# Three product buffers, the front's second half in another PSUM bank, and new slots in a fused audio-tower kernel

## The chip, the core and the metric

The kernel runs on one core of a Trainium2 chip. The metric is the time of one execution on the device in microseconds (us). A core has a matrix engine (TensorE, PE in the views; PEld is its weight load), three engines for element-wise work (VectorE or DVE, ScalarE or ACT, GpSimd or POOL) and SyncE (SP), which issues the transfers. Each engine runs its own program in order; engines wait for one another on semaphores. Matrix products land in PSUM banks, all else lies in SBUF.

## The reference

For 8 batches x of 375 frames the reference computes, with layer norms between:

- h: a linear map over 5 neighbouring frames, relu and a batch norm (371 tokens of 128 channels stay);
- a selective state-space layer, added to h: `xi, z` from a linear map, a causal convolution of 4 taps and silu on `xi`, then for 16 states and 256 channels the recurrence below, the sum over states, `+ xc * D`, `* silu(z)` and a linear map out;
- a layer of 8 experts of which each batch takes 2 (chosen from its mean token), added;
- an attention of one head without output map, added, where one row is left out;
- a layer of 8 experts where every expert takes a set of each batch's tokens, added.

```
h = exp(dt * A) * h + dt * B * u        # per token, 16 states x 256 channels
y = sum over states of h * C
```

## The kernel before

The work is cut into turns. Turn n (0 to 9) holds the scan of batch n, the *front* of batch n+1 (norm, convolution, silus, `B`, `C`, `dt`), the *experts* of batch n-1 and the *attention* with its router of batch n-2. Turns 8 and 9 have no scan; they hold parts 0 to 33 of the last layer's 64, and parts 34 to 63 follow them. Turn 7 has no front, but the first of the last layer's two choices of tokens.

A turn has 32 slots. The tables that end in `_AT` give for each step the slot at which it is put into its engine's program; `turn` walks the slots and each engine emits what stands at a slot. So a slot only orders the instructions of one engine; when they run is up to the semaphores.

The scan of a batch has 16 units of two states each (8 units for each half of the 256 channels), in 8 groups of two units:

- GpSimd makes the *drive* of a group, `dt*u*B` (`drive_group`, L699, two buffers): the drive of group g waits until the scans of group g-2 are done.
- ScalarE makes the *decay* `exp(dt*A)` of a unit (`decay_unit`, L838) into a ring of two units: the decay of unit u waits for `times_c` of unit u-2.
- VectorE runs the recurrence (`scan_unit`, L1082, two instructions for each unit), and multiplies by `C` (`times_c`, L1064) into a product buffer of the group. Scan units and `times_c` alternate in its program, one a slot, and all else of VectorE stands between them.
- GpSimd folds a group's four states into one with two additions (`add_group`, L708 and L710), and TensorE adds that to the y bank of PSUM with a product by the identity (`add_group`, L1391, a *sum* below). The first sum of each half comes behind a product by the diagonal of `D` (L1389). There are two product buffers: `times_c` of group g waits for the sum of group g-2.
- When four sums stand, VectorE multiplies the bank by `silu(z)` (`gate`, L1070); the gate of half 1 falls into the next turn.

The front takes, on TensorE, a mean (L1342), a variance (L1346), the two halves of the convolution (L1350, four products each), the two halves of z (L1355), `B` and `C` (L1375) and `dt` (L1380). The first half of the convolution and of z lies in the front's bank, the second in the a bank, which the experts' tiles use too. ScalarE reads them with silu (L796, L801), between two loads of function tables.

The experts' steps are the output map (`out`, L1417), `h1` (L1098), a norm (mean L1422, L1102, L1426, L1105), the choice of two experts on one row (L1110 to L1126; L1118 is a 1x1 product), the wide products `up` (L1443) with gelu (L879, eight in a row, between two table loads), and `down` (L1452, added at L1139). The attention's are a norm (mean L1466, L1147, square L888, variance L1470, xn L1150), q, k, v (L1473 to L1480), scores (L1496), exp (L909), the turning (L1504, L919), the product with v (L1510, added at L1189), another norm (center L1194, square L888, variance L1518) and the router (L1522 to L1528). The last layer's products are L1535 to L1555, its gelu is L950, and its gates are L938.

Of the kernel before, what the change touches and what calls it, by code (L numbers as in the profile page):

```python
# [10 lines left out]
ACT = mybir.ActivationFunctionType  # L11
# [3 lines left out]
P = 128  # L15
# [19 lines left out]
def audio_tower(nc, x_t, tok_w, vec_in, conv_w, w_in, w_x, w_dt, w_out, gate_w, gate_b, moe0, qkv_w,  # L35
# [24 lines left out]
    with ExitStack() as ctx:  # L60
# [103 lines left out]
        hid1_low_own = [sb(f"hid1_low_own{k}", [P, 2 * TE]) for k in range(2)]  # L164
# [6 lines left out]

        first_phase = ExitStack()
# [54 lines left out]
        weights_hi = sb("weights_hi", [P, 2 * E * 256])  # L227
        hi_areas = [sb(f"hid1_hi{k}", [P, 2 * TE])[:, :] for k in range(2)]
        sb("to_c_area", [P, 352])
# [54 lines left out]
        read_summed = signal("read_summed", NG, head=2)  # L284
# [59 lines left out]
        def grant(eng, s):  # L344
# [4 lines left out]
        DRIVE_AT = (27, 0, 5, 7, 8, 8, 14, 14)  # L349
        PAIRS_AT = (4, 7, 8, 9, 13, 19, 32, 36)  # L350
        SUM_AT = (9, 17, 21, 23, 26, 29, 36, 39)
        GATED_AT = (20, 38)
        PAIRS_END_AT = (7, 7, 8, 12, 13, 16, 25, 42)
        SUM_END_AT = (11, 14, 21, 26, 27, 29, 31, 35)
        GATED_END_AT = (20, 35)
        FRONT_AT = dict(mean=0, center=0, square=0, var=5, rs=1, norm=2, xi0=7, xi1=7, silu=8, z0=11, z1=11, silu1=8,
                        silu_z=8, bc=15, bc_copy=12, dt0=19, abs0=14, dt1=20, abs1=19, soft=19, dtu=20)
        EXPERTS_AT = dict(out=12, h1=10, mean=14, center=11, square=11, var=18, rs=13, norm=14, gate=20, top=15,
                          exp=16, pair=18, wcol=25, weigh=21, mix=23, up0=(27, 27, 28, 28), gelu0=(24, 25, 23, 23),
                          down0=25, add0=28, up1=(25, 28, 28, 28), gelu1=(25, 25, 24, 25), down1=29, add1=30)  # L360
        ATTENTION_AT = dict(mean3=0, center3=0, square3=0, var3=4, rs3=1, norm3=2, q=7, q_copy=2, k=4, k_copy=4, v=8,
# [1304 lines left out]
```

## Time and profile before

| | us |
|---|---|
| three runs | 772.51, 776.43, 777.83 |
| median | 776.43 |
| the profiled execution | 773.43 |
| its span, first to last instruction | 771.6 |

The mean clock granted to TensorE over the span is 0.885. The turns begin, by the first scan unit of each batch, at 51.9, 100.8, 160.2, 223.0, 284.5, 345.9, 407.9 and 468.9 us; the last scan ends at 534.8 us. A line such as `L1082` is a line of the kernel before; "<-" in a list of waits names the engine and line that ended the wait.

### The profile page before, as it was taken

Reading aid. Unit: us, or ns where it says so; the run is one execution under the profiler, and the core shown is the slowest. Engines: PE = TensorE matmul, PEld = TensorE weight load, DVE = VectorE, ACT = ScalarE, POOL = GpSimd, SP = SyncE. Lnnn points to the kernel's source line nnn. Section 1 sums busy time; section 2 is a strip of 40 time slices with the busy share of each in tenths; the row PEclk is TensorE's granted clock in tenths of the full one; section 3 lists DMA queues with packets and bytes.
Section 4 is the critical chain, followed back from the end, with each engine's and each line's share of the span. In section 5 each row is a group of like instructions: output and inputs, shape, how many; then the busy total and the mean of one; then the engine's idle time right before and its main releaser. Section 6 shows DMA issues by size and latency. Waiting matters only on the chain. (4 is left out here: it accounts for less than half of the span.)

```text
span 771.6 us, 7592 instructions
## 1 busy us (share of the span) xinstructions
PE 595.0 (77%) x2128; PEld 379.0 (49%) x2128; DVE 579.9 (75%) x990; ACT 505.0 (65%) x937; POOL 477.5 (62%) x338
## 2 busy tenths in 40 slices
PE   6657456787778688768778776678699988969998
PEld 3323122344444344434344443334286868869897
DVE  2328988699879969978978979989453466558986
ACT  2266546757767857876776784444466788687675
POOL 0048997877768886886786796853443544543343
PEclk9777558799989989998998997767889998999999
DMA  6052521710730640441361171003010000010000
GB/s 152 0 206 116 211 105 48 286 40 3 265 117 3 210 172 1 174 170 40 105 238 41 56 277 54 29 27 120 10 56 11 12 2 1 0 42 9 11 12 21
DMA packets 17607, 66.57 MB, mean 86 GB/s; under 512 B 2822, under 2 KB 6430, under 8 KB 17502
## 3 DMA queue, kind: packets, MB, share of 16 engines
q1 hardware_dynamic: 17278, 65.87, 24.8%
q8 instruction: 17, 0.28, 0.1%
q10 hardware_dynamic: 288, 0.23, 0.1%
q14 instruction: 24, 0.20, 0.1%
HBM read 62.38 MB, written 2.18 MB: 84 GB/s over the span
## 5 line engine op out<-in xcount | busy, mean ns | idle before, releaser
L1082 DVE TENSOR_TENSOR_SCAN psum<-psum,scan_area 128x371 f32<-128x371 f32 x256 | 223.8, 919 | 54.5 <-ACT psum L838 33.7
L699 POOL TENSOR_TENSOR scan_area<-carried,b_area 128x1484 f32<-128x1484 f32 x63 | 193.2, 3072 | 22.0 <-DVE psum L1082 21.3
L838 ACT ACTIVATE psum<-carried,neg_a 128x371 f32<-128x371 f32 x256 | 134.6, 562 | 53.5 <-DVE scan_area L1064 53.4
L708 POOL TENSOR_TENSOR scan_area<-scan_area 128x742 f32<-128x742 f32 x64 | 96.0, 1501 | 85.6 <-DVE scan_area L1064 85.4
L1064 DVE TENSOR_TENSOR scan_area<-psum,c_area 128x742 f32<-128x742 f32 x128 | 118.4, 925 | 13.4 <-PE psum L1391 10.9
L1256 DVE TENSOR_TENSOR hid_g<-hid,psum 128x742 f32<-128x742 f32 x64 | 59.2, 926 | 52.7 <-ACT hid L950 25.2
L1535 PE MATMUL psum<-x_parts,weights_hi 128*128 128x372 f32 x256 | 84.9, 367 | 6.6 <-ACT gates_hl L938 4.3
L950 ACT ACTIVATE hid<-psum,vecs 128x371 f32<-128x371 f32 x128 | 66.1, 569 | 29.6 <-PE psum L1535 29.2
L1391 PE MATMUL psum<-scan_area,ident 128*128 128x371 f32 x128 | 64.3, 590 | 22.7 <-POOL scan_area L710 22.6
L1443 PE MATMUL psum<-xn,expert 128*128 128x371 f32 x128 | 53.6, 544 | 16.3 <-ACT hid L879 15.2
L710 POOL TENSOR_TENSOR scan_area<-scan_area 128x371 f32<-128x371 f32 x64 | 62.3, 973 | 5.0
L955 ACT ACTIVATE hid_hi<-hid_g 128x742 fp32r<-128x742 f32 x64 | 52.7, 824 | 8.2 <-DVE hid_g L1256 8.2
L1535 PEld LDWEIGHTS psum<-x_parts,weights_hi 128*128 128x128 f32 x256 | 49.9, 199 | 11.6 <-DVE hid_g L1256 4.4
L753 POOL TENSOR_TENSOR hid_low_own<-hid_g,hid_hi 128x371 fp32r<-128x371 f32 x32 | 29.4, 942 | 38.2 <-ACT hid_hi L955 38.2
L1391 PEld LDWEIGHTS psum<-scan_area,ident 128*128 128x128 f32 x128 | 28.0, 231 | 45.8 <-POOL scan_area L710 30.3
L1350 PE MATMUL psum<-front_area,w_conv 128*128 128x371 f32 x128 | 46.6, 521 | 5.0 <-ACT front_area L789 5.0
L879 ACT ACTIVATE hid<-psum,expert 128x371 f32<-128x371 f32 x64 | 35.8, 570 | 18.4 <-PE psum L1443 17.2
L1443 PEld LDWEIGHTS psum<-xn,expert 128*128 128x128 f32 x128 | 24.5, 210 | 43.2 <-ACT hid L879 31.6
L1535 PE MATMUL psum<-hid_hi,weights_hi 128*128 128x372 f32 x128 | 44.1, 344 | 0.8 <-DVE hid_low_own L1269 0.8
L1535 PE MATMUL psum<-x_parts,weights_low 128*128 128x372 f32 x128 | 44.3, 346 | 0.0
L1452 PE MATMUL psum<-hid,expert 128*128 128x371 f32 x128 | 43.3, 480 | 0.6
L1535 PE MATMUL psum<-hid_hi,weights_low 128*128 128x372 f32 x128 | 43.0, 336 | 0.0
(222 smaller groups left out, 1183.8 us busy)
## 6 DMA issues: line engine op xcount, KB each, us to landing
b_area<-b_dram SPq DMA_DIRECT2D x32, 742.0 KB, 6.3
c_area<-c_dram SPq DMA_DIRECT2D x32, 742.0 KB, 4.3
expert<-moe SPq DMA_DIRECT2D x16, 514.5 KB, 3.7
weights_raw<-moe_w SPq DMA_DIRECT2D x4, 512.0 KB, 5.5
x_area<-xn SPq DMA_DIRECT2D x8, 185.5 KB, 2.1
out<-out_sb SPq DMA_DIRECT2D x8, 185.5 KB, 1.9
x_area<-x_t SPq DMA_DIRECT2D x1, 562.5 KB, 7.1
x_area<-x_t SPq DMA_DIRECT2D x1, 561.0 KB, 9.3
```

The source lines that it names most:

```text
L699: pool.tensor_tensor(drive[g % 2], dtu[i][:, half:half + 1, :].to_broadcast([P, GROUP, T]), b_rows[:, GROUP * states:GROUP * (states + 1), ...
L708: pool.tensor_tensor(r[:, 0:2, :], r[:, 0:2, :], r[:, 2:4, :], ALU.add).then_inc(pairs_added.sem, 1)
L710: pool.tensor_tensor(r[:, 0, :], r[:, 0, :], r[:, 1, :], ALU.add).then_inc(pairs_added.sem, 1)
L838: act.activation(ring[u % 2][:, k, 0:T], dt[i][:, half, :], ACT.Exp, scale=neg_a[:, at:at + 1])\
L950: ins = act.activation(hid1[e % 2][:, f, :], banks[:, f, 0:T], ACT.Gelu, bias=vec(k))
L955: act.activation(hid1_hi[e % HID].bitcast(F32R), hid1_g[e % 2], ACT.Copy)\
L1064: dve.tensor_tensor(read[u // 2 % 2][:, UNIT * (u % 2):UNIT * (u % 2 + 1), :], ring[u % 2][:, :, 0:T], c_rows[:, UNIT * states:UNIT * (sta ...
L1082: ins = dve.tensor_tensor_scan(h, h, drive[u // 2 % 2][:, UNIT * (u % 2) + k, :], 0.0, ALU.mult, ALU.add)
L1256: dve.tensor_tensor(hid1_g[e % 2], hid1[e % 2], gate_rows[:, 0:T].unsqueeze(1).to_broadcast([P, 2, T]), ALU.mult)\
L1391: mm(y_bank[:, 0:T], ident[:, :], read[g % 2][:, 0, :], start=False, stop=last)\
L1443: mm(place[:, 0:T], w[:, W1_AT + P * m:W1_AT + P * (m + 1)], xn2[:, :], start=True, stop=True).then_inc(a_mm.sem, 1)
L1535: ins = mm(out, w.bitcast(F32R), x.bitcast(F32R), start=(start and k == 0), stop=(stop and k == 2))
```

## The change

- There are three product buffers instead of two (`READS`), so `times_c` of group g waits for the sum of group g-3. The third lies in the scan's area; two tiles of the last layer (`hid1_low_own`), until now in memory of their own, are laid over the areas of the scan.
- The second halves of the front's convolution and z go to the y bank. The convolution's second half now waits for the gate of half 1 of the batch before the one that is scanned, and the first product of a batch's y (the diagonal's) waits until both z silus of the next batch have been read. `out` no longer waits for those silus.
- Every slot table has new numbers. Of these the diff shows two.

```diff
-        hid1_low_own = [sb(f"hid1_low_own{k}", [P, 2 * TE]) for k in range(2)]
...
+        READS = 3
...
-        scan_area = first_sb("scan_area", [P, 4, GROUP * T])
+        scan_area = first_sb("scan_area", [P, 2 + READS, GROUP * T])
         drive = [by_state(scan_area[:, i, :]) for i in range(2)]
-        read = [by_state(scan_area[:, 2 + i, :]) for i in range(2)]
+        read = [by_state(scan_area[:, 2 + i, :]) for i in range(READS)]
...
+        weights_hi = sb("weights_hi", [P, 2 * E * 256])
+        hi_areas = [sb(f"hid1_hi{k}", [P, 2 * TE])[:, :] for k in range(2)]
+        hid1_low_own = [sb(f"hid1_low_own{k}", [P, 2 * TE]) for k in range(2)]
+        sb("to_c_area", [P, 352 + (READS - 2) * GROUP * T - 4 * TE])
         low_areas = [a[:, :] for a in (hid1_low_front, hid1_low_b, *hid1_low_own)]
...
-        read_summed = signal("read_summed", NG, head=2)
+        read_summed = signal("read_summed", NG, head=READS)
...
-        DRIVE_AT = (27, 0, 5, 7, 8, 8, 14, 14)
+        DRIVE_AT = (18, 0, 2, 5, 8, 11, 16, 17)
...
-        SUM_AT = (9, 17, 21, 23, 26, 29, 36, 39)
+        SUM_AT = (13, 19, 20, 27, 27, 33, 33, 40)
...
+        def read_of(b, g):
+
+            return read[(NG * b + g) % READS]
...
-                    act.activation(xc[i][:, half, :], (f_bank, a_bank)[half][:, 0:T], ACT.Silu, bias=vec(CONV_B + half))\
+                    act.activation(xc[i][:, half, :], (f_bank, y_bank)[half][:, 0:T], ACT.Silu, bias=vec(CONV_B + half))\
...
-                    act.activation(zs[i][:, half, :], (f_bank, a_bank)[half][:, 0:T], ACT.Silu).then_inc(f_read.sem, 1)
+                    act.activation(zs[i][:, half, :], (f_bank, y_bank)[half][:, 0:T], ACT.Silu).then_inc(f_read.sem, 1)
...
                 if u % 2 == 0:
-                    wait(dve, read_summed, b, u // 2 - 1)
-                dve.tensor_tensor(read[u // 2 % 2][:, UNIT * (u % 2):UNIT * (u % 2 + 1), :], ring[u % 2][:, :, 0:T], c_rows[:, UNIT * states:UNIT * (states + 1), :],
+                    wait(dve, read_summed, b, u // 2 + 1 - READS)
+                dve.tensor_tensor(read_of(b, u // 2)[:, UNIT * (u % 2):UNIT * (u % 2 + 1), :], ring[u % 2][:, :, 0:T], c_rows[:, UNIT * states:UNIT * (states + 1), :],
...
                 yield FRONT_AT["xi1"]
-                if b >= 3:
-                    wait(pe, a_read[0], b - 2, 0)
-                conv(1, a_bank[:, 0:T])
+                if b >= 2:
+                    wait(pe, y_gated_ready, b - 2, 2)
+                conv(1, y_bank[:, 0:T])
...
-                gates(1, a_bank[:, 0:T])
+                gates(1, y_bank[:, 0:T])
...
                     wait(pe, y_gated_ready, b, half)
+                    if half == 0 and b + 1 < B:
+                        wait(pe, f_read, b + 1, F_Z + 2)
                     mm(y_bank[:, 0:T], diag_d[:, half, :], xc[i][:, half, :], start=True, stop=False)
                 wait(pe, pairs_added, b, 2 * g + 2)
-                mm(y_bank[:, 0:T], ident[:, :], read[g % 2][:, 0, :], start=False, stop=last)\
+                mm(y_bank[:, 0:T], ident[:, :], read_of(b, g)[:, 0, :], start=False, stop=last)\
...
                 wait(pe, y_gated_ready, b, 2)
-                if b + 2 < B:
-                    wait(pe, f_read, b + 2, F_Z + 2)
                 place = tile(A_OUT)
```

Three places of the order follow. The lines of the changed kernel lie some five to seven higher: L1342 is L1347 there, L1391 is L1398, L1350 is L1355, L1417 is L1422, L838 is L843, L888 is L893, L879 is L884, L1082 is L1087, L1064 is L1069, L1070 is L1075, L1194 is L1199, L699 is L704, L708 is L713.

TensorE at the start of turn 5, from the attention's mean on, before:

```order
L1466 MATMUL psum<-h2_0,mean_mat 128x371
L1342 MATMUL psum<-tok_y,mean_mat 128x371
L1391 MATMUL psum<-scan_area,ident 128x371
L1470 MATMUL psum<-a_square,mean_mat 128x371
L1346 MATMUL psum<-front_area,mean_mat 128x371
L1391 MATMUL psum<-scan_area,ident 128x371
L1473 MATMUL psum<-xn3,qkv_sb 128x384
L1476 MATMUL psum<-xn3,qkv_sb 128x371
```

and with the change:

```order
L1471 MATMUL psum<-h2_0,mean_mat 128x371
L1347 MATMUL psum<-tok_y,mean_mat 128x371
L1398 MATMUL psum<-scan_area,ident 128x371 x2
L1475 MATMUL psum<-a_square,mean_mat 128x371
L1351 MATMUL psum<-front_area,mean_mat 128x371
L1478 MATMUL psum<-xn3,qkv_sb 128x384
L1398 MATMUL psum<-scan_area,ident 128x371
L1481 MATMUL psum<-xn3,qkv_sb 128x371
```

The sum of group 5 of batch 4 has moved here from the end of turn 4, where it stood between the two `down`s: two sums now stand ahead of the attention's variance (`a_square`), where one stood. The sum of group 7 stands between q and k.

TensorE from the convolution to the sum of group 0, in the same turn, before:

```order
L1350 MATMUL psum<-front_area,w_conv 128x371 x8
L1480 MATMUL psum<-qkv_sb,xn3 128x128 x3
L1389 MATMUL psum<-carried,diag_d 128x371
L1391 MATMUL psum<-scan_area,ident 128x371
L1355 MATMUL psum<-front_area,w_in_sb 128x371 x2
L1496 MATMUL psum<-k_t,q_t 128x371
L1417 MATMUL psum<-y_gated,w_out_sb 128x371 x2
L1422 MATMUL psum<-h1,mean_mat 128x371
L1375 MATMUL psum<-carried,w_bc 128x371 x2
```

and with the change:

```order
L1355 MATMUL psum<-front_area,w_conv 128x371 x4
L1485 MATMUL psum<-qkv_sb,xn3 128x128 x3
L1355 MATMUL psum<-front_area,w_conv 128x371 x4
L1422 MATMUL psum<-y_gated,w_out_sb 128x371 x2
L1360 MATMUL psum<-front_area,w_in_sb 128x371 x2
L1501 MATMUL psum<-k_t,q_t 128x371
L1427 MATMUL psum<-h1,mean_mat 128x371
L1380 MATMUL psum<-carried,w_bc 128x371 x2
L1396 MATMUL psum<-carried,diag_d 128x371
L1398 MATMUL psum<-scan_area,ident 128x371
```

The eight convolution products are cut into two fours, `out` (`y_gated,w_out_sb`) has moved ahead of z, and the diagonal's product with the first sum has moved from ahead of z (`w_in_sb`) to behind the pair for `B` and `C` (`w_bc`).

VectorE in turn 4, from scan unit 10 to unit 13, before:

```order
L1082 SCALAR_TENSOR_TENSOR psum<-psum,scan_area 128x371 x2
L1189 TENSOR_TENSOR tok_y<-h2_1,psum 128x371
L1070 TENSOR_TENSOR y_gated<-carried,psum 128x371
L1064 TENSOR_TENSOR scan_area<-psum,c_area 128x742
L1194 TENSOR_TENSOR a_centered<-tok_y,psum 128x371
L1130 COPY w_col<-psum 128x2
L1082 SCALAR_TENSOR_TENSOR psum<-psum,scan_area 128x371 x2
L1064 TENSOR_TENSOR scan_area<-psum,c_area 128x742
L1082 SCALAR_TENSOR_TENSOR psum<-psum,scan_area 128x371 x2
L1064 TENSOR_TENSOR scan_area<-psum,c_area 128x742
L1082 SCALAR_TENSOR_TENSOR psum<-psum,scan_area 128x371 x2
```

and with the change:

```order
L1087 SCALAR_TENSOR_TENSOR psum<-psum,scan_area 128x371 x2
L1069 TENSOR_TENSOR scan_area<-psum,c_area 128x742
L1194 TENSOR_TENSOR tok_y<-h2_1,psum 128x371
L1135 COPY w_col<-psum 128x2
L1087 SCALAR_TENSOR_TENSOR psum<-psum,scan_area 128x371 x2
L1069 TENSOR_TENSOR scan_area<-psum,c_area 128x742
L1199 TENSOR_TENSOR a_centered<-tok_y,psum 128x371
L1075 TENSOR_TENSOR y_gated<-carried,psum 128x371
L1087 SCALAR_TENSOR_TENSOR psum<-psum,scan_area 128x371 x2
L1069 TENSOR_TENSOR scan_area<-psum,c_area 128x742
L1087 SCALAR_TENSOR_TENSOR psum<-psum,scan_area 128x371 x2
```

The gate of half 0 (`y_gated`) and the router norm's center (`a_centered`) have moved from ahead of the `times_c` of unit 11 to behind it.

ScalarE in the same turn, around the gelus, before:

```order
L838 ACTIVATE psum<-carried,neg_a 128x371 x4
L888 ACTIVATE a_square<-a_centered 128x371
L867 ACTIVATE b2_mix<-expert1,w_col 128x1
L870 ACTIVATE b2_mix<-expert0,b2_mix,w_col 128x1
L873 ACTIVATE h2_1<-h1,b2_mix 128x371
L838 ACTIVATE psum<-carried,neg_a 128x371 x2
L879 ACT_TABLE_LOAD
L879 ACTIVATE hid0<-psum,expert0 128x371 x4
L879 ACTIVATE hid0<-psum,expert1 128x371 x4
L881 ACT_TABLE_LOAD
L838 ACTIVATE psum<-carried,neg_a 128x371 x4
```

and with the change:

```order
L872 ACTIVATE b2_mix<-expert1,w_col 128x1
L875 ACTIVATE b2_mix<-expert0,b2_mix,w_col 128x1
L878 ACTIVATE h2_1<-h1,b2_mix 128x371
L843 ACTIVATE psum<-carried,neg_a 128x371 x4
L893 ACTIVATE a_square<-a_centered 128x371
L884 ACT_TABLE_LOAD
L884 ACTIVATE hid0<-psum,expert0 128x371 x4
L884 ACTIVATE hid0<-psum,expert1 128x371 x4
L886 ACT_TABLE_LOAD
L843 ACTIVATE psum<-carried,neg_a 128x371 x4
```

The square (`a_square`) has moved from ahead of the decay of unit 13 to between that decay and the table load of the gelus.

Two more moves of the same tables have no rows here. On GpSimd, in every turn, the drive of group 4 stands ahead of the additions of group 2, that of group 2 ahead of those of group 0, and the preparation of the next batch (L675, L678 and its first drive) ahead of the additions of group 5. On ScalarE two table loads fewer are in turns 8 and 9 (one at L923, one at L950).

## Rows read from the trace of the kernel before

**Rows 1.** Page, busy time: us, share of the span, instructions.

```profile
PE 595.0 (77%) x2128; PEld 379.0 (49%) x2128; DVE 579.9 (75%) x990; ACT 505.0 (65%) x937; POOL 477.5 (62%) x338
```

**Rows 2.** Busy time by stretch: turns 0 and 4 (start:end, length, each engine, clock).

```profile
51.90:100.80 48.90, 25.16 (x48) 11.72 (x48) 43.17 (x52) 27.16 (x49) 45.29 (x26) 0.60 0.55 201
...
284.50:345.90 61.40, 48.14 (x153) 25.87 (x153) 52.42 (x89) 44.46 (x89) 46.92 (x27) 0.94 0.34 121
```

**Rows 3.** Waits of VectorE, turn 4: line, releaser, total us, times, longest.

```profile
DVE psum L1082 <- ACT psum L838: 5.1, 1, 5.1
...
DVE scan_area L1064 <- PE psum L1391: 0.8, 1, 0.8
...
DVE h L1098 <- PE psum L1417: 0.7, 1, 0.7
...
DVE e_centered L1102 <- PE psum L1422: 0.2, 1, 0.2
...
DVE s_max L1175 <- PE psum L1496: 0.2, 1, 0.2
```

**Rows 4.** Timeline of ScalarE, turn 4: start, duration, instruction, idle before it.

```profile
328.01 1.06 ACT L838 ACTIVATE psum<-carried,neg_a 128x371 f32<-128x371 f32 x2 [0.30 <-DVE scan_area L1064]
...
329.09 1.28 ACT L879 ACT_TABLE_LOAD   x1
...
337.62 2.06 ACT L838 ACTIVATE psum<-carried,neg_a 128x371 f32<-128x371 f32 x4
```

**Rows 5.** Timeline of VectorE, turn 4: a gate product and its successor.

```profile
297.69 0.53 DVE L1070 TENSOR_TENSOR y_gated<-carried,psum 128x371 f32<-128x371 f32 x1
298.13 0.92 DVE L1064 TENSOR_TENSOR scan_area<-psum,c_area 128x742 f32<-128x742 f32 x1
```

**Rows 6.** Timeline of ScalarE, turn 4: the square.

```profile
325.96 0.50 ACT L888 ACTIVATE a_square<-a_centered 128x371 f32<-128x371 f32 x1
```

**Rows 7.** Timeline of TensorE, start of turn 5.

```profile
349.09 1.45 PE L1391 MATMUL psum<-scan_area,ident 128*128 128x371 f32 x2
350.33 1.18 PE L1470 MATMUL psum<-a_square,mean_mat 128*128 128x371 f32 x2
```

**Rows 8.** Waits of VectorE, turn 0.

```profile
DVE scan_area L1064 <- PE psum L1391: 2.7, 3, 2.0
DVE psum L1082 <- POOL scan_area L699: 1.6, 3, 0.9
```

**Rows 9.** Waits of VectorE, turn 1.

```profile
DVE scan_area L1064 <- PE psum L1391: 3.4, 2, 2.1
...
DVE h L1098 <- PE psum L1417: 0.9, 1, 0.9
```

**Rows 10.** Waits of VectorE, turn 7.

```profile
DVE psum L1082 <- ACT psum L838: 1.8, 2, 1.4
DVE tok_y L1189 <- PE psum L1510: 1.5, 1, 1.5
```

**Rows 11.** Waits of TensorE, 534.8 to 700 us.

```profile
PE psum L1496 <- ACT probs L909: 5.7, 3, 2.6
PE psum L1535 <- ACT gates_hl L938: 4.3, 1, 4.3
```

**Rows 12.** Timeline of ScalarE, turn 4: the two z silus.

```profile
303.01 1.10 ACT L801 ACTIVATE carried<-psum 128x371 f32<-128x371 f32 x2 [0.52 <-PE psum L1355]
```

**Rows 13.** Timeline of TensorE, turn 4: the pair for B and C.

```profile
307.06 1.41 PE L1375 MATMUL psum<-carried,w_bc 128*128 128x371 f32 x4
```

**Rows 14.** Timeline of VectorE, turn 4: scan unit 6.

```profile
307.79 1.75 DVE L1082 TENSOR_TENSOR_SCAN psum<-psum,scan_area 128x371 f32<-128x371 f32 x2
```

**Rows 15.** Timeline of VectorE, turn 1: the 1x1 product.

```profile
129.52 1.88 DVE L1118 TENSOR_TENSOR gate_tmp<-top_v 1x1 f32<-1x1 f32 x1
```

**Rows 16.** Timeline of GpSimd, turn 1: two drives in a row.

```profile
125.26 6.13 POOL L699 TENSOR_TENSOR scan_area<-carried,b_area 128x1484 f32<-128x1484 f32 x2
```

**Rows 17.** The 1x1 product by line: count, shortest, median, longest ns.

```profile
L1118 DVE TENSOR_TENSOR gate_tmp<-top_v x8: 128/518/1884, 129.5 to 557.4; 1x1 f32<-1x1 f32 x8
```

More of the change, by code:

```diff
@@ L358, in audio_tower @@
[L358 to L361, printed above, removed]
-                            v_copy=8, low=8, lowest=8, score=(12, 16, 20), top=(10, 12, 14), exp=(9, 13, 15),
-                            scale=15, diag=15, turn=(21, 21, 21), turned=(15, 17, 14), attn=23, add=20, mean4=23,
-                            center4=21, square4=23, var4=27, rs4=29, norm4=29, router=30, top4=30, exp4=28, prob4=30,
-                            gates=30, gates_copy=30)
@@ L366, in audio_tower @@
-        EXPERTS_END_AT = dict(out=3, h1=5, mean=8, center=6, square=8, var=12, rs=13, norm=10, gate=16, top=14,
-                              exp=16, pair=17, wcol=16, weigh=17, mix=18, up0=(18, 19, 20, 21),
-                              gelu0=(16, 19, 19, 22), down0=26, add0=26, up1=(22, 22, 25, 25), gelu1=(17, 22, 23, 25),
-                              down1=30, add1=30)
-        ATTENTION_END_AT = dict(mean3=2, center3=0, square3=6, var3=3, rs3=8, norm3=3, q=6, q_copy=8, k=12, k_copy=8,
-                                v=12, v_copy=8, low=25, lowest=13, score=(13, 16, 15), top=(3, 13, 12),
-                                exp=(16, 16, 16), scale=17, diag=17, turn=(17, 18, 19), turned=(18, 18, 19), attn=20,
-                                add=19, mean4=22, center4=24, square4=24, var4=26, rs4=26, norm4=25, router=30,
-                                top4=27, exp4=27, prob4=27, gates=31, gates_copy=26)
@@ new lines, in audio_tower @@
+        ATTENTION_AT = dict(mean3=0, center3=0, square3=0, var3=3, rs3=1, norm3=2, q=6, q_copy=3, k=8, k_copy=5, v=9,
+                            v_copy=8, low=11, lowest=9, score=(12, 14, 18), top=(10, 12, 14), exp=(10, 12, 15),
+                            scale=15, diag=13, turn=(23, 23, 23), turned=(15, 18, 18), attn=23, add=21, mean4=24,
+                            center4=23, square4=24, var4=27, rs4=29, norm4=29, router=31, top4=30, exp4=29, prob4=30,
+                            gates=31, gates_copy=31)
@@ new lines, in audio_tower @@
+        EXPERTS_END_AT = dict(out=4, h1=8, mean=10, center=8, square=9, var=13, rs=12, norm=10, gate=15, top=13,
+                              exp=16, pair=16, wcol=17, weigh=17, mix=18, up0=(18, 19, 20, 21),
+                              gelu0=(18, 20, 20, 21), down0=27, add0=25, up1=(17, 26, 23, 23), gelu1=(20, 20, 22, 23),
+                              down1=28, add1=28)
+        ATTENTION_END_AT = dict(mean3=0, center3=1, square3=5, var3=4, rs3=9, norm3=5, q=8, q_copy=9, k=12, k_copy=9,
+                                v=12, v_copy=9, low=20, lowest=28, score=(15, 15, 15), top=(9, 9, 10),
+                                exp=(15, 16, 14), scale=11, diag=15, turn=(16, 18, 16), turned=(17, 18, 16), attn=20,
+                                add=22, mean4=22, center4=22, square4=22, var4=27, rs4=27, norm4=23, router=28,
+                                top4=28, exp4=29, prob4=28, gates=30, gates_copy=30)
```

40 lines of the change are left out of this document (20 added, 20 removed).

## The prediction

> **What bounds the kernel.** I went from the busy times to the stretches by turn, then to VectorE's waits in each, then to the timelines around the longest. No engine is full over the span: TensorE 77%, VectorE 75%, ScalarE 65%, GpSimd 62% [rows 1]. By turn it is clearer. In turn 4, which stands for turns 3 to 6, VectorE is busy 52.4 of 61.4 us; in turn 0 GpSimd is, with 45.3 of 48.9 [rows 2]. So a steady turn has 9 us in which VectorE stands still, and its list of waits says for whom: 5.1 us once for a decay of ScalarE, 0.8 for a sum (the buffer that `times_c` wants back), 0.7 for `out`, 0.2 each for two smaller products of TensorE [rows 3].
>
> The 5.1 us are a hole ahead of scan unit 14. ScalarE runs the decay of unit 13 at 328.01, then loads a table at 329.09, does the eight gelus, loads the other table and has the next decay only at 337.62 [rows 4]. The decay of unit 13 itself could start only when `times_c` of unit 11 was done. So a steady turn is a ring of two pieces: VectorE from scan 14 around to the next turn's `times_c` 11, and from there ScalarE with decay 13 and the gelu block, 8.5 us (337.62 - 329.09), which VectorE can fill only up to `times_c` 13. Time that is saved on the first piece shortens the turn; time moved out of it into the hole does so too; time put on ScalarE between the two lengthens it. The change moves some of each.
>
> **Turns 3 to 6, each.** Off the first piece:
> - The wait for `out`, 0.7 us. `out` needs only the gated y of the batch before, and now stands ahead of z. With it go the two waits of 0.2 us that hang on the tiles behind it. I take 1.1 us, between 0 (another product is then the late one) and 1.1 [rows 3].
> - The gate of half 0 and the center go behind `times_c` 11. A gate takes 0.44 us of VectorE's time start to start (298.13 - 297.69) [rows 5]; the center is the same shape. That is 0.9 us, covered by the hole, which with 5.1 us has room. Were the hole gone, they would cost 0.9 again.
>
> Against it:
> - The square now lies between decay 13 and the gelu's table load: 0.5 us on ScalarE's piece [rows 6].
> - Two sums instead of one stand ahead of the attention's variance, in a stretch where TensorE is slow: a sum starts 1.24 us before what follows it (350.33 - 349.09) [rows 7], where two of the same size elsewhere take 1.41 together [rows 13]. The normalised tokens then come up to 1.24 us later to VectorE. Part of that VectorE spends on other work, so I put 0.3 us there; bounds 0 and 1.24.
> - The 0.8 us for the sum that `times_c` 0 waits for. The third buffer asks for an older sum, but that sum now stands where the newer one stood, right behind the front's mean. I leave the wait as it is; bounds 0 to 0.8 gained.
>
> Sum: -1.1 - 0.9 + 0.5 + 0.3 = -1.2 us, four times -4.8. Turn 2 has the same ring without the first two waits in full; I put -0.7.
>
> **Turns 0 and 1.** In turn 0 `times_c` waits 2.7 us for sums, 2.0 of it at once, and a scan waits for drives 1.6 us, 0.9 at once [rows 8]. With a third buffer the 2.0 go. Drives come earlier in GpSimd's program and the next batch's first drive ahead of the last additions: the 0.9 go. -2.9. In turn 1 the two waits for sums of 3.4 us shrink to about 0.8, what the first of them leaves in a steady turn [rows 3, 9], and the 0.9 for `out` halves: -3.0. But the last additions now stand behind that drive, one drive's length (3.07 us, half of 6.13) [rows 16], and the front's norm and the gate of half 1 stand behind their sums: I put 2.0 back, between 0 and 3.07. Turns 0 and 1: -3.9.
>
> **Turn 7.** Of the 1.8 us for decays 1.4 go, since that decay stands ahead of the copies of the turned scores; the 1.5 for the attention's product go, with rounds of the choice put ahead of the addition [rows 10]. Two sums at the slow pace ahead of the variance cost 1.2 here [rows 7], as VectorE has less to put there. -1.7.
>
> **Behind the scans.** The count of products stays. What TensorE waits for is scores' exp, 5.7 us in three waits, and the second choice's gates, 4.3 us at once [rows 11]. The second choice's last rounds now stand up to four slots earlier and a score a part of the last layer later: I take 2 us of each. The router and an expert's down product stand ahead of part 7 of the last layer now and wait there for a norm: +1.5. Nothing behind part 34 moves. -2.5, between +1.5 (only the new wait) and -8.5 (both old ones gone).
>
> Two table loads fewer are 1.28 us each by [rows 4], on ScalarE where it isn't the bound: nothing. The Trainium skill ("ScalarE: Activation LUTs", section "What ACT_TABLE_LOAD costs") puts a drain of 1.38 us beside each load. Here the decay before a load ends at 329.07 and the load begins at 329.09 [rows 4], so no drain shows, and by the rule the two would be 5.3 us, still on ScalarE.
>
> **Sum.** -4.8 - 0.7 - 3.9 - 1.7 - 2.5 = -13.6 us against the profiled execution's 773.4: 759.8. That execution is 3.0 below the median of the three runs (776.4). Since it is one of a spread of 5 us, I put the forecast at 760.
>
> **Rivals.**
> - *The gain falls into the hole* (13%). If the gelu block starts no earlier, because what ScalarE has ahead of it is late, shorter VectorE work only widens the 5.1 us. Against it: decay 13 waited for `times_c` 11 and not the reverse (the 0.30 us of idle time in [rows 4]). Then the steady turns and turn 2 give +0.5 each at worst for the square: 773.4 - 3.9 - 1.7 - 2.5 + 2.5 = 768, and without the tail's gain 770.
> - *The 1x1 product of the experts' choice is held by a drive* (6%). In turn 1 it lasts 1.88 us and ends at 131.40, as two drives end (125.26 + 6.13 = 131.39); its median is 0.52 and its shortest 0.13 [rows 15 to 17]. The drives move. If one starts just ahead of it, VectorE stands for up to a whole drive, 3.07 us instead of 0.52, in seven turns: +17.9, 778. Against it: the drive that it meets follows scan 7, as it does now. The Trainium skill ("SBUF — State Buffer", section "Who interferes with whom") says that a VectorE instruction with two SBUF inputs and a GpSimd one that reads SBUF share a port which the first to come holds to its end; rows 15 and 16 agree.
> - *The y bank is held too long* (7%), the one on the slow side. The diagonal's product, and with it all sums of a batch, now waits for both z silus and stands behind B and C; three buffers let `times_c` run to unit 5 without it, and unit 6 needs sum 0. The z silus end at 304.11 [rows 12]; the pair for B and C starts two products in 1.25 us or so [rows 13], the diagonal and the sum as many again: sum 0 at about 306.7. Scan 6, ahead of `times_c` 6, starts at 307.79 [rows 14] and, 1.4 earlier, would end near 308.1. That leaves 1.4 us. If TensorE's pace there is that of [rows 7], the four take 5 us and VectorE waits 1.0 in each of seven turns: 767. From 3.4 us behind my reckoning on (2 us of wait in seven turns) the whole gain is gone; at turn 1's 3.4 us of waiting for sums [rows 9] it is 760 + 24 = 784. TensorE is at 0.94 of its clock over turn 4, but at 0.60 over turn 0 [rows 2], so it is likely only early.
> - *The tail turns worse* (10%): its new wait without its gains, 764.
>
> **Numbers.** The forecast has 64%. Within its bounds, steady turns by 1 us each either way and the tail from -8.5 to +1.5, it reaches from 751 to 768; the first rival adds up to 771. Beyond that lie the two slow rivals in their worse halves, and a few per cent below. So 751 to 771. A measurement can tell about 1%, 7.8 us, from no change: 768.7 and 784.2 are the bounds. Faster: forecast nearly all (0.62), tail (0.09), mild y bank (0.03): 0.74. Same: the first rival and the rest of the mild cases, 0.19. Slower: 0.07.
>
> **What would show it.** In the changed trace's turn 4: no wait of `h1` for `out`; the hole still 4 to 5.5 us; a turn of 60.2 us instead of 61.4; a new short wait of the normalised tokens for the variance's exp; `times_c` 6 without a wait (against the y bank). In turn 0, no wait of 2 us of `times_c`. The 1x1 product near 0.5 us. The prediction is wrong if the hole grows by what the other waits lose, or if a gelu block lasts other than 8.5 us.

## The result

The changed kernel takes 769.9 us (median), the kernel before, timed alternately with it, 775.1. The ratio is 0.9942, with a 95% interval of 0.9916 to 0.9967. So the change is 0.6% faster. The forecast was 760, within 751 to 771. The time lies at the upper end of the range and the gain is a third of the one forecast. That it lies within the range is luck: by the bounds of its terms the prediction reached to 768, and the last 3 us were put there for a rival that did not happen.

The two profiled executions compare by stretch as follows (us; a turn from the first scan unit of its batch to that of the next):

| | before | after | difference | forecast |
|---|---|---|---|---|
| ahead of the first scan | 51.9 | 52.8 | +0.9 | 0 |
| turn 0 | 48.9 | 45.8 | -3.1 | -2.9 |
| turn 1 | 59.4 | 59.2 | -0.2 | -1.0 |
| turn 2 | 62.8 | 63.7 | +0.9 | -0.7 |
| turns 3 to 6 | 61.4, 61.4, 61.9, 61.0 | 61.3, 61.3, 61.8, 60.9 | -0.4 | -4.8 |
| turn 7 | 66.0 | 62.8 | -3.2 | -1.7 |
| behind the last scan | 236.8 | 237.5 | +0.7 | -2.5 |
| span | 771.6 | 767.1 | -4.5 | -13.6 |

The page's busy times and the stretches of turns 0 and 4, columns as in [rows 1, 2]:

```profile
PE 598.0 (78%) x2128; PEld 382.3 (50%) x2128; DVE 579.3 (76%) x990; ACT 501.8 (65%) x935; POOL 477.5 (62%) x338
```

```profile
52.80:98.70 45.90, 21.96 (x46) 10.11 (x46) 43.17 (x52) 26.07 (x47) 44.20 (x24) 0.65 0.58 212
282.80:344.10 61.30, 49.34 (x153) 26.98 (x153) 52.49 (x90) 44.70 (x88) 46.96 (x27) 0.92 0.33 121
```

VectorE and GpSimd are as busy in turn 4 as in [rows 2], TensorE 1.2 us more, at a clock of 0.92 instead of 0.94.

The steady turns are where the forecast gain is missing. VectorE's waits in turn 4 of the changed kernel, columns as in [rows 3]:

```profile
DVE psum L1087 <- ACT psum L843: 4.6, 1, 4.6
DVE tok_y L1194 <- PE psum L1515: 1.1, 1, 1.1
DVE scan_area L1069 <- PE psum L1398: 0.8, 1, 0.8
...
DVE xn L1155 <- ACT psum L899: 0.6, 1, 0.6
```

Against [rows 3], the wait of `h1` for `out` is gone, and so is the one of `e_centered`. The hole ahead of scan unit 14 is 4.6 us instead of 5.1. The 0.8 us for the sum stayed. The normalised tokens (L1155) wait 0.6 us. All that was forecast. The second row was not: the addition of the attention (`tok_y`, L1194, which was L1189) waits 1.1 us for the attention's product, where it had waited for nothing. In turn 2 it waits 2.3 us:

```profile
DVE tok_y L1194 <- PE psum L1515: 2.3, 1, 2.3
```

This is TensorE in that stretch of turn 4: a small product of the experts' choice (L1429 before, L1434 after), the second `dt` product, the three turnings of the scores (L1504 before, L1509 after) and the attention's product (L1510, L1515). Columns as in [rows 7]. Before:

```profile
313.84 0.20 PE L1429 MATMUL psum<-gate_w_sb,pooled 128*1 128x8 f32 x2 [2.04 <-DVE xn L1105]
313.97 0.89 PE L1380 MATMUL psum<-front_area,w_dt_sb 128*128 128x371 f32 x2
314.69 0.79 PE L1391 MATMUL psum<-scan_area,ident 128*128 128x371 f32 x2
315.98 0.94 PE L1504 MATMUL psum<-diag,probs 128*128 128x128 f32 x6 [0.50 <-ACT diag L914]
317.50 0.94 PE L1504 MATMUL psum<-diag,probs 128*128 128x128 f32 x6 [0.58 <-ACT probs_t L919]
319.01 0.91 PE L1504 MATMUL psum<-diag,probs 128*115 128x128 f32 x6 [0.58 <-ACT probs_t L919]
319.76 0.79 PE L1391 MATMUL psum<-scan_area,ident 128*128 128x371 f32 x2
320.51 2.14 PE L1510 MATMUL psum<-probs_t,v_sb 128*128 128x371 f32 x6
```

After:

```profile
311.07 0.19 PE L1434 MATMUL psum<-gate_w_sb,pooled 128*1 128x8 f32 x2 [0.79 <-DVE xn L1110]
311.20 0.89 PE L1385 MATMUL psum<-front_area,w_dt_sb 128*128 128x371 f32 x2
313.21 0.94 PE L1509 MATMUL psum<-diag,probs 128*128 128x128 f32 x6 [1.13 <-ACT diag L919]
314.73 0.94 PE L1509 MATMUL psum<-diag,probs 128*128 128x128 f32 x6 [0.58 <-ACT probs_t L924]
317.32 0.91 PE L1509 MATMUL psum<-diag,probs 128*115 128x128 f32 x6 [1.65 <-ACT probs_t L924]
318.81 3.55 PE L1515 MATMUL psum<-probs_t,v_sb 128*128 128x371 f32 x6 [0.58 <-ACT probs_t L924]
```

Two things are to be seen. The two sums that lay on either side of the turnings (L1391 at 314.69 and 319.76) are no longer there, and TensorE stands idle 1.13 us ahead of the first turning and 1.65 ahead of the third, where it stood 0.50 and 0.58. And the attention's product takes 3.55 us instead of 2.14. The granted clock of the stretch says why it takes longer (start:end, length, busy time of TensorE, its weight load, VectorE, ScalarE, GpSimd, then the clock):

```profile
315.90:322.70 6.80, 5.50 (x26) 3.49 (x26) 6.70 (x11) 4.78 (x12) 3.60 (x3) 1.00 0.73 248
```

```profile
313.20:322.40 9.20, 6.37 (x25) 3.81 (x25) 7.97 (x13) 7.08 (x14) 5.91 (x5) 0.84 0.77 277
```

Before, TensorE has its full clock of 2.4 GHz there (1.00). After, it has 0.84 over a stretch whose turnings last what they lasted before, so most of the product at its end ran at the lower level of 1.2 GHz. In turns 2 to 6 of the changed kernel the product took 4.08, 3.66, 3.55, 3.56 and 3.46 us; before, 2.14 in all five. The longest idle time of the two listings is one of before, though: 2.04 us ahead of the small product (313.84), where it is 0.79 after.

The 1.65 us ahead of the third turning come from ScalarE, which copies each turned block out of PSUM:

```profile
314.19 0.49 ACT L924 ACTIVATE probs_t<-psum 128x384 f32<-128x384 f32 x1 [1.02 <-PE psum L1509]
...
315.79 1.07 ACT L843 ACTIVATE psum<-carried,neg_a 128x371 f32<-128x371 f32 x2
316.80 0.47 ACT L924 ACTIVATE probs_t<-psum 128x384 f32<-128x384 f32 x1
```

The decay of unit 10 (315.79) now stands ahead of the second copy. It could start only when the `times_c` of unit 8 was done, and the copy follows it.

### The profile page after: what moved, and what is told of

Read it like the earlier page. It is cut to its first block and busy times, and to the rows that moved or that the text cites. A ratio compares the mean times of both kernels' runs of the same rounds, so it can differ in the third digit from the quotient of the medians.

```text
span 767.1 us, 7595 instructions
## 1 busy us (share of the span) xinstructions
PE 598.0 (78%) x2128; PEld 382.3 (50%) x2128; DVE 579.3 (76%) x990; ACT 501.8 (65%) x935; POOL 477.5 (62%) x338
## 5 line engine op out<-in xcount | busy, mean ns | idle before, releaser
L1087 DVE TENSOR_TENSOR_SCAN psum<-psum,scan_area 128x371 f32<-128x371 f32 x256 | 223.9, 919 | 50.1 <-ACT psum L843 29.9
L704 POOL TENSOR_TENSOR scan_area<-carried,b_area 128x1484 f32<-128x1484 f32 x63 | 193.2, 3074 | 47.4 <-DVE psum L1087 46.9
L843 ACT ACTIVATE psum<-carried,neg_a 128x371 f32<-128x371 f32 x256 | 135.2, 563 | 48.5 <-DVE scan_area L1069 48.1
L713 POOL TENSOR_TENSOR scan_area<-scan_area 128x742 f32<-128x742 f32 x64 | 96.1, 1501 | 54.3 <-DVE scan_area L1069 54.3
L1069 DVE TENSOR_TENSOR scan_area<-psum,c_area 128x742 f32<-128x742 f32 x128 | 118.5, 926 | 7.1 <-PE psum L1398 4.7
L1261 DVE TENSOR_TENSOR hid_g<-hid,psum 128x742 f32<-128x742 f32 x64 | 59.3, 926 | 48.9 <-ACT hid L955 26.9
L1398 PE MATMUL psum<-scan_area,ident 128*128 128x371 f32 x128 | 63.6, 605 | 19.1 <-POOL scan_area L715 19.1
L1448 PE MATMUL psum<-xn,expert 128*128 128x371 f32 x128 | 52.0, 527 | 7.9 <-ACT hid L884 3.6
L960 ACT ACTIVATE hid_hi<-hid_g 128x742 fp32r<-128x742 f32 x64 | 52.7, 824 | 8.2 <-DVE hid_g L1261 8.2
L1398 PEld LDWEIGHTS psum<-scan_area,ident 128*128 128x128 f32 x128 | 29.9, 241 | 45.3 <-POOL scan_area L715 26.8
L1355 PE MATMUL psum<-front_area,w_conv 128*128 128x371 f32 x128 | 48.0, 526 | 5.0 <-ACT front_area L794 5.0
L884 ACT ACTIVATE hid<-psum,expert 128x371 f32<-128x371 f32 x64 | 35.7, 569 | 20.4 <-PE psum L1448 19.1
L680 POOL TENSOR_TENSOR carried<-carried,front_area 128x742 f32<-128x742 f32 (+1 forms) x9 | 13.2, 1464 | 45.7 <-ACT front_area L832 45.7
```

Of the source, the lines that this page charges most:

```text
L704: pool.tensor_tensor(drive[g % 2], dtu[i][:, half:half + 1, :].to_broadcast([P, GROUP, T]), b_rows[:, GROUP * states:GROUP * (states + 1), ...
L713: pool.tensor_tensor(r[:, 0:2, :], r[:, 0:2, :], r[:, 2:4, :], ALU.add).then_inc(pairs_added.sem, 1)
L843: act.activation(ring[u % 2][:, k, 0:T], dt[i][:, half, :], ACT.Exp, scale=neg_a[:, at:at + 1])\
L960: act.activation(hid1_hi[e % HID].bitcast(F32R), hid1_g[e % 2], ACT.Copy)\
L1069: dve.tensor_tensor(read_of(b, u // 2)[:, UNIT * (u % 2):UNIT * (u % 2 + 1), :], ring[u % 2][:, :, 0:T], c_rows[:, UNIT * states:UNIT * (s ...
L1087: ins = dve.tensor_tensor_scan(h, h, drive[u // 2 % 2][:, UNIT * (u % 2) + k, :], 0.0, ALU.mult, ALU.add)
```

## The experiments

Two theories explain the wait of 1.1 us. COPIES: the copy behind the decay makes the third turning late. CLOCK: TensorE falls to its lower clock in this stretch, because sums were taken out of it and it stands idle instead. The rival to both is that the wait is a mere place in the order and another would take it.

**The copies alone.** On the changed kernel, ScalarE's copies and the small exp of the choice go back to their order before:

```diff
-        EXPERTS_AT = dict(... exp=17, ...
+        EXPERTS_AT = dict(... exp=16, ...
-                            scale=15, diag=13, turn=(23, 23, 23), turned=(15, 18, 18), ...
+                            scale=15, diag=13, turn=(23, 23, 23), turned=(15, 17, 17), ...
```

> The changed kernel, but ScalarE's second and third copy of the turned scores stand ahead of the decay of unit 10 again (and the one-row exp right behind the decay of unit 9), as before the change; TensorE's order stays. In the changed kernel VectorE waits 1.1 us in a steady turn (2.3 in turn 2) for the attention's product, which is new. Theory COPIES (the decay put ahead of the copy delays the third turning by 1.1 us): the third turning starts 1.1 us earlier against scan unit 8, VectorE's wait for the attention's product falls to 0 to 0.2 us, turn 4 falls from 61.3 to about 60.2, the product itself still takes about 3.5 us, and the time falls by about 6 us (five turns by 1.1). Theory CLOCK (the product is late because TensorE runs it at the low clock, 3.55 us instead of 2.14, since sums that lay between the turnings moved away): the wait stays at 0.7 us or more and the turn at 61.

Measured: 768.3 us, ratio to the kernel before 0.9904 (0.9874 to 0.9934), 1.6 us below the changed kernel. Turns 2 to 6: 63.3, 60.9, 62.0, 61.4, 61.6. TensorE in turn 4:

```profile
310.02 0.94 PE L1509 MATMUL psum<-diag,probs 128*128 128x128 f32 x6 [1.13 <-ACT diag L919]
311.54 1.65 PE L1509 MATMUL psum<-diag,probs 128*128 128x128 f32 x6 [0.58 <-ACT probs_t L924]
313.77 1.63 PE L1509 MATMUL psum<-diag,probs 128*115 128x128 f32 x6 [0.58 <-ACT probs_t L924]
315.97 4.08 PE L1515 MATMUL psum<-probs_t,v_sb 128*128 128x371 f32 x6 [0.58 <-ACT probs_t L924]
```

The third turning comes at even steps (idle 0.58 each), as COPIES wanted. But the clock now falls already at the second turning, 1.65 us instead of 0.94, and the product takes 4.08. In turns 3 and 5 it took 2.14 and in turns 2, 4 and 6 4.08. So COPIES by itself doesn't explain the loss: with the copies back, the wait in turn 4 is still 0.9 us.

**Copies and TensorE's order.** Besides, the sums go back to where they lay, one ahead of the turnings and one behind:

```diff
-        SUM_AT = (13, 19, 20, 27, 27, 33, 33, 40)
+        SUM_AT = (13, 19, 21, 23, 27, 33, 33, 40)
-                            ... turn=(23, 23, 23), ...
+                            ... turn=(21, 21, 21), ...
```

> The kernel e1_copies, and besides TensorE's order around the turnings is that of before: the sum of group 2 behind the second dt product, the turnings, the sum of group 3, the attention's product. COPIES: nothing more is gained than in e1_copies (the wait is gone already), and the product may be fast or slow without effect. CLOCK: the product takes about 2.1 us again, the wait is gone only here, turn 4 about 60.2, and the time is about 6 us below the changed kernel.

Measured: 762.9 us, ratio 0.9846 (0.9781 to 0.9910). The product takes 2.14 us in all of turns 2 to 6, its wait is gone in turn 4, and the turns are 60.9, 59.0, 60.1, 59.7 and 59.8. No other wait took the place of the one that is gone. That is CLOCK, and it is the gain that was forecast for turns 3 to 6 (60.2 us) and somewhat more. The clock of the same stretch:

```profile
306.30:313.00 6.70, 5.53 (x27) 3.59 (x27) 6.60 (x11) 4.66 (x11) 3.49 (x3) 1.00 0.78 252
```

Turn 7 was 66.6 us instead of 62.8, with a wait that this edit made:

```profile
DVE scan_area L1069 <- PE psum L1398: 5.4, 2, 4.8
```

**The last scanned batch mended.** In turn 7 two of the sums have a table of their own and now stood behind the turnings:

```diff
-        SUM_END_AT = (11, 23, 23, 25, 26, 28, 36, 36)
+        SUM_END_AT = (11, 14, 21, 25, 26, 28, 36, 36)
```

> The kernel e3_both with the sums of groups 1 and 2 of the last scanned batch moved ahead of the turnings (slots 14 and 21 instead of 23). In e3_both turn 7 took 66.6 us instead of 62.8 in the changed kernel, with waits of 5.4 us of times_c for a sum, 4.8 of it at once. If that is because these two sums stand behind the turnings there, turn 7 falls to about 62.8 and the time to about 759. If turn 7 has another cause (the clock), it stays at 65 or more and the time at 762 to 764.

Measured: 758.4 us, ratio 0.9778 (0.9721 to 0.9836), turn 7 62.0. The two sums were the cause.

**TensorE's order without the copies.** The kernel just told, with ScalarE's order as in the changed kernel:

```diff
-                            ... turn=(21, 21, 21), turned=(15, 17, 17), ...
+                            ... turn=(21, 21, 21), turned=(15, 18, 18), ...
```

(and `exp=17` again.)

> The kernel e6_both_end without the change on ScalarE: TensorE's order around the turnings as before, ScalarE's second and third copy behind the decay of unit 10 as in the changed kernel. Theory CLOCK (TensorE falls to the low clock where sums were taken out from between the turnings): the attention's product takes 2.1 us, the wait for it is 0 to 0.3 us and turn 4 is 60.0 to 60.3, nearly all of e6_both_end. Theory COPIES: the wait stays near 0.8 us or more and turn 4 at 61.

Measured: 759.8 us, ratio 0.9794 (0.9735 to 0.9852), within 1.4 us of the kernel with both. The product took 2.27, 2.14, 2.75, 2.42 and 2.14 us in turns 2 to 6, and these turns 61.7, 58.9, 60.0, 62.1 and 58.5. So TensorE's order carries nearly all of the gain, with the late copy still there. Its clock is not as steady as with both. In turn 4 TensorE still stands idle 1.66 us ahead of the third turning, and the product takes 2.75:

```profile
310.51 1.31 PE L1509 MATMUL psum<-diag,probs 128*115 128x128 f32 x6 [1.66 <-ACT probs_t L924]
```

**The idle time filled.** If it is the idle time that lets the clock fall, then work of no use in it should make the kernel faster. To the kernel with the copies alone one product is added:

```diff
                     wait(pe, f_read, b, F_DT if b == 0 else F_DT + half)
+                    if b and half:
+                        mm(dt_bank(b, half)[:, 0:T], w_dt_sb[:, P * half:P * (half + 1)], bc_f32, start=True, stop=True)
                     mm(dt_bank(b, half)[:, 0:T], w_dt_sb[:, P * half:P * (half + 1)], bc_f32, start=True, stop=True)\
```

> The kernel e1_copies with one product more in each front but the first: the second dt product is issued twice (the same values to the same place), 0.6 us of TensorE in a stretch of 1.1 us in which it stands idle ahead of the turnings. Nothing waits longer for it by the profile. CLOCK: with less idle time there the clock holds, the turnings and the attention's product take 0.94 and 2.14 us in all steady turns, the turns are near 60 and the time is 3 to 5 us below e1_copies. If the idle time is not what lets the clock fall, the product stays at 3 to 4 us in some turns and the time at that of e1_copies or 1 us above.

Measured: 760.3 us, ratio 0.9809 (0.9752 to 0.9866): 8 us below the kernel without the added product, 768.3, and the intervals of the two ratios don't overlap. No semaphore was taken out of the program and no instruction was moved. TensorE in turn 4, after the doubled product, and the clock of the stretch:

```profile
307.37 0.94 PE L1511 MATMUL psum<-diag,probs 128*128 128x128 f32 x6 [0.50 <-ACT diag L919]
308.88 0.94 PE L1511 MATMUL psum<-diag,probs 128*128 128x128 f32 x6 [0.58 <-ACT probs_t L924]
310.40 0.91 PE L1511 MATMUL psum<-diag,probs 128*115 128x128 f32 x6 [0.58 <-ACT probs_t L924]
311.89 2.14 PE L1517 MATMUL psum<-probs_t,v_sb 128*128 128x371 f32 x6 [0.58 <-ACT probs_t L924]
```

```profile
307.30:314.10 6.80, 4.99 (x26) 3.40 (x26) 6.70 (x11) 4.70 (x12) 3.60 (x3) 1.00 0.74 232
```

The idle time ahead of the first turning is 0.50 us instead of 1.13, the turnings and the product have the full clock, and the product takes 2.14 us in turns 2 to 7. So the cause is shown: more work for TensorE ahead of the turnings, even work of no use, keeps its clock up there. Which idle time lets it fall, and how long it has to be, is not shown; the 2.04 us of the kernel before did no harm.

The gain is not that of the product alone. The length of a turn and its mean granted clock, without and with the added product:

| turn | without: us | clock | with: us | clock |
|---|---|---|---|---|
| 2 | 63.3 | 0.88 | 60.2 | 0.99 |
| 3 | 60.9 | 0.92 | 60.8 | 0.92 |
| 4 | 62.0 | 0.86 | 60.8 | 0.92 |
| 5 | 61.4 | 0.92 | 59.6 | 0.96 |
| 6 | 61.6 | 0.86 | 60.5 | 0.92 |

Turns 3 and 5 had their product at 2.14 us already. Turn 5 gains all the same, as its clock rises; turn 3, whose clock stays, gains nothing. In turns 3, 4 and 6 the clock still falls with the added product, only later, behind the attention's product. This is such a stretch in turn 4:

```profile
317.20:320.40 3.20, 2.99 (x5) 1.04 (x4) 2.00 (x4) 3.15 (x8) 3.20 (x2) 0.50 0.77 284
```

**The filler alone.** The same added product on the changed kernel, with ScalarE's late copy left in:

> The changed kernel with nothing but the second dt product issued twice (the same values to the same place): every other instruction stands where it stood, so ScalarE's copies are still behind the decay of unit 10 and TensorE still stands idle 1.65 us ahead of the third turning. If idle time ahead of the turnings is what lets the clock fall: the attention's product takes 2.1 us instead of 3.5 in most of turns 2 to 6, its wait falls from 1.1 to 0.3 us or less, the time by 3 to 6 us. If the idle 1.65 us behind it is enough by itself, the product stays at 3.5 us and the time at that of the changed kernel.

Measured: 770.9 us, ratio 0.9943 (0.9911 to 0.9976), the time of the changed kernel. The product took 4.08, 3.53, 3.39, 3.83 and 3.83 us in turns 2 to 6. So the filler alone is not enough: with the idle time ahead of the third turning left at 1.63 us in turn 4, the clock still falls. Against the changed kernel's 769.9, the copies alone give 1.6 us (768.3) and the filler alone -1.0 (770.9), neither clear of the noise, as the intervals of the three ratios overlap; both together give 9.6 (760.3).

**The third buffer alone.** The kernel before, with its slots and banks, and only the third product buffer in the place of the two moved tiles:

```diff
-                    wait(dve, read_summed, b, u // 2 - 1)
+                    wait(dve, read_summed, b, u // 2 + 1 - READS)
```

(with the buffers as in the change's diff.)

> The kernel before with the third product buffer and the moved tiles alone: every slot and the banks of before. If the third buffer is what gained in turns 0 and 1: turn 0 is 2 us shorter than 48.9, turn 1 2 us shorter than 59.4; in a steady turn times_c of unit 0 finds its sum done, so its wait of 0.8 us goes and the turn falls from 61.4 to 60.6: in all 6 to 9 us below the kernel before. Rival: the gain is one of the new slots, and the buffer alone moves the stop to the next wait (turn 0's drives, in turn 4 the hole): within 3 us of the kernel before.

Measured: 770.2 us, ratio 0.9931 (0.9901 to 0.9960), as much as the whole change. Both expectations miss: turn 0 is 48.2 us, not 47, though the 2.0 us of waiting for a sum in [rows 8] are gone. The next wait stands in their place, a decay behind the front's silus:

```profile
DVE psum L1086 <- ACT psum L842: 2.1, 1, 2.1
```

Turns 1 and 2 are 1.2 and 0.9 us shorter. In turn 4 the 0.8 us for the sum went, as expected, and other waits took all of it:

```profile
DVE s_max L1179 <- PE psum L1500: 0.4, 1, 0.4
DVE front_area L1056 <- ACT psum L790: 0.4, 1, 0.4
DVE xn L1154 <- ACT psum L898: 0.3, 1, 0.3
```

Of these, the last two are new and the first was 0.2 [rows 3]; the turn is 61.3. The product had 2.14 us here in turns 2 to 6: the buffer, with the slots and banks of before, lets the clock be. No run has the new banks alone.

**The sum of group 5 back in its own turn.** On the changed kernel:

```diff
-        SUM_AT = (13, 19, 20, 27, 27, 33, 33, 40)
+        SUM_AT = (13, 19, 20, 27, 27, 31, 33, 40)
```

> The changed kernel with one number changed: the sum of group 5 goes from the start of the next turn (between the front's mean and the attention's variance) to the end of its own, behind the second down product. If the price of the two sums at the turn's start is what it looks like, VectorE's wait of 0.8 us of times_c 0 for that sum and its wait of 0.5 us for the normalised tokens both go, a steady turn falls by 1.0 to 1.3 us, and the time by 5 to 7 us. Rival: the sum then holds TensorE in its own turn, for GpSimd's additions come late (turn 0, 1), or the next wait (front's mean, 0.6 us) grows: 0 to 2 us.

Measured: 769.7 us, ratio 0.9932 (0.9903 to 0.9961), 0.2 below the changed kernel. By the time this is the rival. But the profile shows turns 5 and 6 at 59.9 and 59.1 us and turns 3 and 4 at 61.9 and 61.1, so it says little while the clock falls in one turn and not in another. In turn 5 the product took 2.14 us, with the idle times of the changed kernel ahead of it (1.13 and 1.63 us); in turns 3, 4 and 6 it took 3.85, 3.33 and 3.53. So these idle times do not let the clock fall every time.

**The same with the product at 2.14 us.** On the kernel with copies, order and the last batch mended:

```diff
-        SUM_AT = (13, 19, 21, 23, 27, 33, 33, 40)
+        SUM_AT = (13, 19, 21, 23, 27, 31, 33, 40)
```

> The kernel e6_both_end with the sum of group 5 moved to the end of its own turn, behind the second down product, as in e5_sum5. There, with the clock falling in most turns, the move showed nothing in the time but two turns of 59.1 and 59.9 us. With the clock held in the turnings: the waits of 0.8 us of times_c 0 for this sum and of 0.4 us for the normalised tokens go, steady turns of 58.8 to 59.2 us, 753 to 755 in all. If the next wait takes their place, as in the kernel with the third buffer alone, where that wait also went and the turn stayed at 61.3: 757 to 759.

Measured: 755.6 us, ratio 0.9739 (0.9674 to 0.9804). It is the fastest kernel of this study, some 14 us below the changed one and 2.9 below the kernel that it was made from; that last difference is not clear of the noise, as the two intervals overlap. Turns 2 to 6 are 61.0, 60.6, 59.1, 59.6 and 57.9. In turn 4 the wait of `times_c` is gone and the normalised tokens still wait 0.5 us, so half of what was expected came.

**Order and filler.** The kernel with copies, order and the last batch mended, with the added product as well:

> The kernel e6_both_end with the second dt product issued twice, as in e11_fill. In e6_both_end the turnings and the attention's product are at the full clock already in turns 2 to 6. If the filled idle time helps only there, nothing is left to gain: within 1.5 us of e6_both_end, or 0.6 us slower a turn if TensorE then makes VectorE wait. If it holds the clock at other places too (the start of the next turn): 2 us or more below.

Measured: 757.2 us, ratio 0.9768 (0.9712 to 0.9824), 1.3 us below the kernel without it, which is within the noise, the turns being the same to 0.1 us. Where the idle time is filled by useful work, the filler has nothing left to give.

**The tables of turns 8 and 9.** On the changed kernel, the six tables of the last batches, the parts and the second choice as before (with `out` one slot later, behind its sums):

```diff
-        PARTS8_AT = (9, 16, 17, 17, 17, 18, 17, 20, 29, 29, 31, 31, 31, 31)
+        PARTS8_AT = (10, 17, 17, 17, 17, 18, 18, 20, 22, 26, 26, 25, 31, 31)
```

(and the others in the same way.)

> The changed kernel with the tables of turns 8 and 9 (experts and attention of the last batches, parts of the last layer, the second choice) as before the change. In the changed kernel the stretch behind the last scan is 0.7 us longer than before the change. If the new tables there cost or give nothing, the time is within 1.5 us of the changed kernel; if they gain and only the later start of the tail eats it, it is 2 to 4 us slower.

Measured: 773.9 us, ratio 0.9979 (0.9946 to 1.0011), 4.0 slower than the changed kernel. So the new tables there do gain, against the old ones on the same front. Behind the last scan it takes 242.2 us, the changed kernel 237.5, the kernel before 236.8. What the tail gained was used up by what reaches it: turn 7 and the tail together take 302.8 us before, 300.3 after and 306.1 with the old tables. Behind the new turn 7 the old tables are 5.4 us worse than behind the old one: TensorE is busy 2.4 us longer there (208.9 for 206.5), at a granted clock of 0.92 instead of 0.94, and waits 3.2 us instead of 1.4 for the square ahead of a variance. Why, was not tried; that stays open.

## Why the prediction was wrong

- **The step that failed: turns 3 to 6, the list of what speaks against the change.** It priced the square, the second sum and the wait that stayed, and gave -1.2 us a turn; measured, -0.1, beyond its bound of 1 us either way. It left out the attention's product and so put its wait at nothing, without a reason. The sums of groups 2 and 3 were taken from around the turnings, and no price was put on that. In the changed kernel TensorE stands idle there, the clock falls, and the product, 3.5 us instead of 2.14, ends 1.1 us after VectorE wants it. ScalarE's copy behind the decay of unit 10, a move of the same tables, adds to it. With both undone the steady turns are 59.0 to 60.1 us, 0.1 to 1.2 below what the step had forecast (60.2). Of the 9.1 us that are missing in the span, 4.4 are lost here, 1.6 in turn 2 and 3.2 behind the last scan.
- **The signs that it gave for being wrong** did not show it: the hole didn't grow, and the gelu block lasted 8.52 us (327.27 to 335.79). Both look at the second piece of the ring; the new wait lies in the first.
- **Turn 2** has the same cause: 4.08 us for the product and a wait of 2.3 us, and +0.9 where -0.7 was forecast. With the order back it is 60.9 us.
- **The terms of that step that held** are the wait for `out` (gone), the two moved operations in the hole's cover (hole 4.6 us) and the 0.8 us that stay. The normalised tokens wait 0.4 to 0.7 us where 0.3 was put, within the bounds. Of the two waits of 0.2 us only one went.
- **Turn 0**: forecast -2.9, measured -3.1, which is in part luck. Of before, all waits for sums and drives went, 2.7 and 1.6 us [rows 8], and 0.8 for a step of ScalarE in the front: 5.1 us, more than was put. And 2.0 us of waiting for decays came, which was not put. The 0.8 us of before, and the wait that came:

```profile
DVE front_area L1052 <- ACT psum L786: 0.8, 1, 0.8
```

```profile
DVE psum L1087 <- ACT psum L843: 2.0, 2, 1.7
```

  The third buffer alone gave 0.7 of the 2.0 put down to it, as this decay behind the silus came late there too.
- **Turn 1**: forecast -1.0, measured -0.2. The waits for sums and for `out` went as put, 3.4 to 0.8 and 0.9 to 0.4, yet the gates wait 2.5 us for their sums and the front's norm 1.2: 3.7 us against the 2.0 put back, above its bound of 3.07.

```profile
DVE y_gated L1075 <- PE psum L1398: 2.5, 2, 1.6
DVE front_area L1057 <- ACT psum L791: 1.2, 1, 1.2
DVE scan_area L1069 <- PE psum L1398: 0.8, 1, 0.8
DVE h L1103 <- PE psum L1422: 0.4, 1, 0.4
```

- **Turn 7**: -3.2 for -1.7. The waits of [rows 10] for decays are gone, and that for the attention's product is 0.7 us instead of 1.5. The price for two sums ahead of the variance was too high: the normalised tokens show no wait there.
- **Behind the scans**: +0.7 for -2.5, inside its bounds. The wait for the second choice's gates went from 4.3 to 2.5 us, nearly as put, but those for the scores' exp grew from 5.7 to 6.1, where 2 us less were put, and the router's new wait is 2.0, where 1.5 was put [rows 11]:

```profile
PE psum L1501 <- ACT probs L914: 6.1, 3, 3.1
...
PE psum L1540 <- ACT gates_hl L943: 2.5, 1, 2.5
...
PE psum L1527 <- DVE xn L1204: 2.0, 1, 2.0
```

- **The rivals.** The hole didn't swallow the gain. The 1x1 product lasted 0.53 us in turn 4, as before. The y bank made no wait at `times_c` 6. The fourth came nearest: the tail ended 3.2 us above its forecast, where that rival had 4.0. But the larger part of what is missing, in turns 2 to 6, is in none of the four.
- **The table loads**: two fewer, and nothing that shows, as forecast.

What would have shown it in the trace before: TensorE's rows around the turnings have the full clock with two sums among them. The question to ask was what the clock does when they leave. The Trainium skill ("TensorE: Matmul & The Clock Gate", section "A second HAM failure mode: psum-queue depth-cycling") tells of a kernel where TensorE is idle for short times between groups of products often enough that its clock goes up and down. The trace agrees: in the changed kernel no idle time around the turnings was longer than 1.65 us, and the product behind them took 3.55 us instead of 2.14. The length of one idle time does not tell it in advance, as the 2.04 us of the kernel before show.

## What to carry to other kernels

A product that nobody waits for may still be worth its place: in a thinly filled stretch of TensorE it keeps the clock up for the one that is waited for. Before moving work out of such a stretch, list what is left in it, its idle times, and what the product that is waited for would cost at the lower level of the clock. And where an edit has many parts, a part alone may give as much as the whole: here the third buffer by itself gave 5 us, and the new slots and banks then gave 2.4 more in turn 0 and took 2.7 in turns 1 and 2.

## What was not expected of the hardware

- A redundant product made the kernel 8 us faster (768.3 to 760.3), with the granted clock over the whole span of the profiled executions going from 0.873 to 0.901.
- The clock's fall is not the same in each turn of one execution, though the order is: with the copies alone the product took 4.08, 2.14, 4.08, 2.14 and 4.08 us in turns 2 to 6.
- The same 16 convolution products ahead of the first scan took 6.75 us in the profiled execution before and 8.29 in the one after, of the same instructions in the same order. That is the +0.9 ahead of the first scan. It is not the change: in the other kernels here with the changed front the first scan starts at 50.8 to 52.7 us.
